# Two-layer image network on one core: router steps reordered and shortened, image loops written out

## What was changed

It has four parts.

1. The five loops (TensorE, ScalarE, VectorE, GpSimd, SP) are written out: `for n in range(...)` in place of `Fori`, so that all eight images are straight code with constants.
2. On ScalarE square, copy and factor of the second half go ahead of `a_windows(first)`; on TensorE windows of `first` goes behind var(1,1), and logits of `first` behind the router.
3. The router's top two are sought in the logits in PSUM. The weights come from one exponential e = exp(second - best) on 8 elements a row: 1 / (1 + e) and e / (1 + e). One-hot compare and product are done for both at once (128 elements a row).
4. On TensorE hidden 1 goes ahead of combine, the b2 term directly behind combine and projections (0,1), (0,2), and the other four projections up to (1,2) behind it; on ScalarE gelu 1 goes ahead of the copy of combine.

```diff
--- before.py
+++ after.py
@@ main_order @@
-              "router", ("hidden", 0), "start", "combine", ("hidden", 1)]
+              "router", ("hidden", 0), "start", ("hidden", 1), "combine"]
@@ table of projections @@
-PROJECTIONS_AFTER = {"router": [(0, 0)], "combine": [(0, 1), (0, 2)], ("hidden", 1): [(0, 3), (1, 0)],
-                     "start completed": [(1, 1), (1, 2)], ("expert", 0): [(1, 3)]}
+PROJECTIONS_AFTER = {"router": [(0, 0)], "combine": [(0, 1), (0, 2)],
+                     "start completed": [(0, 3), (1, 0), (1, 1), (1, 2)], ("expert", 0): [(1, 3)]}
@@ tensor, stages_b_to_d @@
                     if first is not None:
+                        if name == ("var", 1, 1):
+                            a_windows(first)
+                        if name == "router":
+                            a_logits(first)
                         for t, p in PROJECTIONS_AFTER.get(name, []):
                             a_project(first, t, p)
-                        if name == ("centred", 1, 1):
-                            a_windows(first)
-                        if name == ("var", 1, 1):
-                            a_logits(first)
...
-                    if name == ("hidden", 1):
+                    if name == "combine":
                         start_completed(n)
...
-            with pe.Fori(0, IMAGES - 2) as n:
+            for n in range(IMAGES - 2):
                 stages_b_to_d(n, n + 1, n + 2)
@@ scalar, stages_b_to_d @@
                 deviation(1, 0, n)
+                centred(1, 1, n)
+                deviation(1, 1, n)
                 if first is not None:
                     a_windows(first)
-                centred(1, 1, n)
-                deviation(1, 1, n)
 
                 act.wait_ge(rsub_ready, n + 1)
-                act.activation(PROBS, PROBS, ACT.Exp).then_inc(rexp_ready, 1)
+                act.activation(RSTAT[:, 1, :], RSTAT[:, 0, :], ACT.Exp).then_inc(rexp_ready, 1)
                 act.preload_act_table(ACT.Gelu)
...
                 gelu(0)
+                gelu(1)
                 evacuate("combine", n, combt_ready, lambda ps: act.activation(COMB_T[:], ps[0:EXPERTS, :], ACT.Copy))
-                gelu(1)
@@ vector, stages_b_to_d @@
-                over_e = [128, TT, EXPERTS]
-                link(dve.tensor_reduce(RSTAT[:, 0, :], logits, AX.X, ALU.max))
-                link(dve.tensor_tensor(PROBS, logits, RSTAT[:, 0, :].unsqueeze(2).broadcast_to(over_e), ALU.subtract))
-                dve.sem_inc(free, 1)
+                for t in range(TT):
+                    last = dve.max(BEST[:, t, :], logits[:, t, :])
+                link(last)
+                link(dve.tensor_tensor(RSTAT[:, 0, :], BEST[:, :, 1], BEST[:, :, 0], ALU.subtract))
                 dve.sem_inc(rsub_ready, 1)
-                dve.wait_ge(rexp_ready, n + 1)
-                link(dve.tensor_reduce(RSTAT[:, 1, :], PROBS, AX.X, ALU.add))
-                link(dve.reciprocal(RSTAT[:, 2, :], RSTAT[:, 1, :]))
-                link(dve.tensor_tensor(PROBS, PROBS, RSTAT[:, 2, :].unsqueeze(2).broadcast_to(over_e), ALU.mult))
                 fence(dve)
                 for t in range(TT):
-                    last = dve.max(BEST[:, t, :], PROBS[:, t, :])
+                    last = dve.max_index(BEST_AT[:, t, :], BEST[:, t, :], logits[:, t, :])
                 link(last)
-                fence(dve)
-                for t in range(TT):
-                    last = dve.max_index(BEST_AT[:, t, :], BEST[:, t, :], PROBS[:, t, :])
-                link(last)
-                link(dve.tensor_tensor(RSTAT[:, 0, :], BEST[:, :, 0], BEST[:, :, 1], ALU.add))
-                link(dve.tensor_scalar(RSTAT[:, 1, :], RSTAT[:, 0, :], 1e-12, None, ALU.max))
-                link(dve.reciprocal(RSTAT[:, 2, :], RSTAT[:, 1, :]))
-                dve.tensor_tensor(BEST_W, BEST[:, :, 0:2], RSTAT[:, 2, :].unsqueeze(2).broadcast_to([128, TT, 2]), ALU.mult)
+                dve.sem_inc(free, 1)
                 link(dve.tensor_copy(BEST_ATF, BEST_AT[:, :, 0:2]))
-                iota = w("iota").rearrange("p (t e) -> p t e", t=TT)
-                for k in range(2):
-                    last = dve.tensor_tensor(PICK[:, k], iota, BEST_ATF[:, :, k:k + 1].broadcast_to(over_e), ALU.is_equal)
-                link(last)
-                for k in range(2):
-                    last = dve.tensor_tensor(PICK[:, k], PICK[:, k], BEST_W[:, :, k:k + 1].broadcast_to(over_e), ALU.mult)
-                link(last)
+                over_k = [128, 2, TT, EXPERTS]
+                iota = w("iota").rearrange("p (t e) -> p t e", t=TT).unsqueeze(1).broadcast_to(over_k)
+                link(dve.tensor_tensor(PICK, iota, BEST_ATF.rearrange("p t k -> p k t").unsqueeze(3).broadcast_to(over_k),
+                                       ALU.is_equal))
+                dve.wait_ge(rexp_ready, n + 1)
+                link(dve.tensor_scalar(RSTAT[:, 2, :], RSTAT[:, 1, :], 1.0, 1e-12, ALU.add, ALU.max))
+                link(dve.reciprocal(BEST_W[:, :, 0], RSTAT[:, 2, :]))
+                link(dve.tensor_tensor(BEST_W[:, :, 1], RSTAT[:, 1, :], BEST_W[:, :, 0], ALU.mult))
+                link(dve.tensor_tensor(PICK, PICK, BEST_W.rearrange("p t k -> p k t").unsqueeze(3).broadcast_to(over_k),
+                                       ALU.mult))
                 link(dve.tensor_tensor(COMB, PICK[:, 0], PICK[:, 1], ALU.add))
...
@@ gpsimd, first_taps @@
-                    if k == TAPS_BESIDE_ATTENTION and not isinstance(m, int):
+                    if k == TAPS_BESIDE_ATTENTION and m > 1:
                         pool.wait_ge(comb_ready, m - 1)
```

More of the change, by code:

```diff
@@ L205 @@
 LATE_STEPS = 2
-LINKS_B = 67 - 4 - TT
+LINKS_B = 51
 def hybrid_layers(nc, x, x_by_window, packed, gains, out, table):
@@ L282, in hybrid_layers @@
         spare = PT[:, GROUPS + 1].rearrange("p t q -> p (t q)")
-        PROBS, BEST, BEST_AT, COMB, PICK = (
-            spare[:, i * TT * EXPERTS:(i + k) * TT * EXPERTS] for i, k in ((0, 1), (1, 1), (2, 1), (3, 1), (4, 2)))
-        PROBS, BEST, BEST_AT, COMB = (v.rearrange("p (t e) -> p t e", t=TT) for v in (PROBS, BEST, BEST_AT, COMB))
+        BEST, BEST_AT, COMB, PICK = (
+            spare[:, i * TT * EXPERTS:(i + k) * TT * EXPERTS] for i, k in ((1, 1), (2, 1), (3, 1), (4, 2)))
+        BEST, BEST_AT, COMB = (v.rearrange("p (t e) -> p t e", t=TT) for v in (BEST, BEST_AT, COMB))
         BEST_AT = BEST_AT.bitcast(U32)
@@ L430, in _ @@
             load_x(2)
-            with sp.Fori(0, IMAGES - 3) as n:
+            for n in range(IMAGES - 3):
                 image_traffic(n, n + 1, n + 2, n + 3)
@@ L896, in _ @@
             a_windows(1)
-            with act.Fori(0, IMAGES - 2) as n:
+            for n in range(IMAGES - 2):
                 stages_b_to_d(n, n + 1, n + 2)
@@ L1293, in _ @@
                 step()
-            with dve.Fori(0, IMAGES - 2) as n:
+            for n in range(IMAGES - 2):
                 stages_b_to_d(n, n + 1, n + 2)
@@ L1411, in _ @@
             window_stage(1)
-            with pool.Fori(0, IMAGES - 2) as n:
+            for n in range(IMAGES - 2):
                 window_stage(n + 2)
```

## The computation

```python
# layer 0, per image
x  = x + window_attention(x) + lepe_5x5(v)       # 256 windows of 2x2 pixels, each takes 4 of them as keys (top_k)
h1 = relu(dwconv_3x3(x @ w_fc1 * g + b))         # 512 hidden channels
x  = x + (h1 @ w_fc2 * g + b)
# layer 1, per image, tokens t [1024, 128]
t  = t + attention(layernorm(t))                 # 4 heads, scores times a distance mask, softmax
u  = layernorm(t)                                # the "tokens" of the mixture of experts
logits = u @ router_w.T                          # 8 experts
probs  = softmax(logits)
rw, re = top_k(probs, 2)
rw     = rw / max(rw.sum(), 1e-12)
combine[token, re] = rw                          # zero elsewhere
out = t + u + sum_e combine[:, e] * (gelu(u @ w1[e] + b1[e]) @ w2[e] + b2[e])
```

## Where the time went without the edit

| | |
|---|---|
| median of 3 runs | 1851.02 us (1848.04 to 1852.74) |
| the profiled execution, its own time | 1859.01 us |
| its span in the trace | 1857.2 us |
| granted clock of TensorE, mean of the span | 0.917 of full |
| TensorE matmul busy | 1587.7 us (85%) |
| GpSimd busy | 1248.7 us (67%) |
| VectorE busy | 1094.8 us (59%) |
| ScalarE busy | 899.8 us (48%) |

### Its profile

One profiled execution on the slowest core, in us unless ns is written; L12 is line 12 of the kernel. 1 busy time (PEld: TensorE's weight loads), 2 busy tenths in 40 slices (PEclk: granted clock), 3 DMA queues, 4 the chain that ended last, 5 costly groups with the idle time before them and its releaser, 6 DMA issues.

```text
span 1857.2 us, 45702 instructions
## 1 busy us (share of the span) xinstructions
PE 1587.7 (85%) x18240; PEld 1008.7 (54%) x18240; DVE 1094.8 (59%) x2429; ACT 899.8 (48%) x1217; POOL 1248.7 (67%) x709
## 2 busy tenths in 40 slices
PE   2903669999898999999898999999898999898987
PEld 1501335665475656665475646665475647664665
DVE  3492267655675657655675657655675667532754
ACT  0000128732595238732594248732694349633962
POOL 2598899669983899669984899669984898000000
PEclk9656789998899899998999899998999999898999
DMA  3301200021000300021000300021000300000000
GB/s 122 130 9 45 92 13 1 14 95 45 12 13 1 122 27 4 13 79 60 13 13 1 128 22 3 13 93 47 12 13 1 126 13 2 1 13 1 1 1 12
DMA packets 32308, 66.38 MB, mean 36 GB/s; under 512 B 6240, under 2 KB 19552, under 8 KB 31968
## 3 DMA queue, kind: packets, MB, share of 16 engines
q0 software_dynamic: 9216, 33.56, 5.1%
q1 hardware_dynamic: 22880, 29.80, 5.0%
HBM read 46.56 MB, written 12.58 MB: 32 GB/s over the span
## 4 chain that ended last, share of the span: by engine, by line
PE 67%; DVE 9%; ACT 8%; POOL 7%; issue 6%; SPq 1%; DMA 1%; DVEq 0%; ACTq 0%; POOLq 0%
PE psB L444 17%; PE psB L607 10%; PE psB L576 8%; PE psA L656 6%; PE psB L625 6%; PE psA L517 6%; PE psB L587 3%; ACT P L816 2%; ACT PT L824 2%; DVE STACKED L1185 2%; POOL PROD L1346 2%; POOL KV L1324 2%; PE psA L459 2%; PE psB L592 2%; POOL PROD L1365 1%
## 5 line engine op out<-in xcount | busy, mean ns | idle before, releaser
L1138 DVE CUSTOM_DVE_ANT_0 P<-psB,W 128x1024 f32<-128x1024 f32 x256 | 313.4, 1224 | 140.2 <-PE psB L444 112.0
L816 ACT ACTIVATE P<-P,NEGMAX 128x1024 f32<-128x1024 f32 x256 | 293.7, 1147 | 18.2 <-DVE NEGMAX L1146 16.9
L1324 POOL TENSOR_TENSOR KV<-KVSEL,Q 128x1024 f32<-128x1024 f32 x120 | 284.2, 2402 | 26.1 <-DVE KVSEL L1002 12.4
L607 PE MATMUL psB<-W,P 128*128 128x128 f32 x2048 | 282.2, 280 | 10.0 <-ACT P L816 8.6
L1365 POOL TENSOR_TENSOR PROD<-PROD 128x1024 f32<-128x1024 f32 x180 | 277.7, 1543 | 14.1
L607 PEld LDWEIGHTS psB<-W,P 128*128 128x128 f32 x2048 | 227.7, 142 | 78.3 <-issue 47.2
L824 ACT ACTIVATE PT<-psB 128x1024 f32<-128x1024 f32 x256 | 261.8, 1023 | 15.1 <-PE psB L607 11.5
L444 PE MATMUL psB<-TN,W 128*128 128x512 f32 (+1 forms) x512 | 253.6, 630 | 12.4 <-DVEq L1188 9.3
L1343 POOL TENSOR_SCALAR KVSEL<-V_PAD,W 128x1024 f32<-128x1024 f32 x98 | 115.1, 1175 | 187.9 <-DVEq L1249 140.7
L1346 POOL TENSOR_TENSOR PROD<-PROD,KVSEL 128x1024 f32<-128x1024 f32 x98 | 231.8, 2365 | 8.2
L444 PE MATMUL psB<-STACKED 96*128 96x512 f32 x512 | 190.0, 453 | 18.2 <-DVEq L1189 18.2
(11 more groups left out here) (130 smaller groups left out, 2207.5 us busy)
## 6 DMA issues: line engine op xcount, KB each, us to landing
window_table<-KV SPq DMA_DIRECT2D x8, 1024.0 KB, 4.0
X<-x_by_window_dram SPq DMA_DIRECT2D x8, 512.0 KB, 4.9
XLEPE<-P SPq DMA_DIRECT2D x128, 32.0 KB, 1.9
out_dram<-PT SPq DMA_DIRECT2D x8, 512.0 KB, 3.5
W<-packed_dram SPq DMA_DIRECT2D x1, 3714.5 KB, 11.5
PROD<-x_dram SPq DMA_DIRECT2D x7, 512.0 KB, 3.6
KVSEL<-window_table,CHOSEN POOLq DMA_INDIRECT x64, 6.4
FC<-packed_dram SPq DMA_DIRECT2D x8, 64.0 KB, 2.2
```

The source lines that it names most:

```text
L607: mm = pe.transpose(ps[:, t * 128:(t + 1) * 128], P[:, i % P_BUFFERS, t * 128:(t + 1) * 128], ident)
L816: act.activation(P[:, b, :], P[:, b, :], ACT.Exp, bias=NEGMAX[:, b, 1:2], accum_out=L[:, q, h:h + 1]).then_inc(p_ready, 1)
L1138: dve.tensor_tensor_reduce(P[:, b, :], ps[:], w("band", at, at + TOK), 1.0, -3.0e38, ALU.mult, ALU.max, NEGMAX[:, b, 0:1]).then_inc(free, 1)
L1324: pool.tensor_tensor(PRODUCTS[i % 2].rearrange("p (k c) -> p k c", c=C), KVSEL[:, t, keys, 0:C], Q[:, t, q, :].unsqueeze(1).broadcast_to([ ...
```

## Forecast, written ahead of the run

TensorE was taken to bound the kernel, with pauses and clock falls at loop returns. Gains 42.1 + 2.2 + 22.8 - 2.4 = 64.7 us took the profiled 1859.0 to 1794.3, for a median 1786 us; range 1773 to 1807.

## Measured

The kernel now needs 2.5% less time.

The changed kernel takes 1804.5 us (median of 4 runs, 1801.83 to 1806.0) against 1850.7 us. The ratio is 0.975, with a 95% interval of 0.9731 to 0.9768. It is faster, by 46.2 us where 64.7 were forecast; 1804.5 lies inside the range, near its slow end. The forecast's own range ended at 1796 us; the measured time lies in the stretch up to 1807 that was added for what lies between the forecast and rivals 1 and 2. That the range holds is due to this allowance, not to the sum.

The account below looks back on a forecast made before the run.

Parts of the forecast that it names:

- Rival 1: Router part gives nothing: TensorE's clock falls in new places, or VectorE, without its wait, sets the end; 1809 us, chance 0.14.
- Rival 2: At the loop returns only the pause goes and the clock falls anyway: 18.2 us instead of 42.1; 1810 us, chance 0.05.
- Loops: Writing loops out: five TensorE returns at 8.42 us, 42.1 us, plus 2.2 us for image 0's jump into the loop.
- elsewhere I put them at nothing: Register instructions between waits, outside the stretch from last expert row to V: removing them was counted as no gain.
- I take 8.42 because rows 3 and 6 are this very kernel doing it.: Last expert to V: each return costs 8.42 us, 53.49 at a return against 45.07 at the loop's exit into image 6.
- Image 0's 2.2 us: Issue time before the loop's first VectorE instruction in image 0, taken as the jump into the loop: 2.2 us gained.
- Square first and top two: Before and behind the router: router 3.2 us sooner, COMB another 1.8 us sooner, 5.0 us in all.
- In the new order I find no wait: TensorE, router to first expert: combine comes after COMB, and projections cover ScalarE's copies of combine and start.
- I take 18.0, a gain of 0.6 us: Router to first expert, images 0 to 5: 18.0 us if the same clock dip stays, 16.3 if the clock holds; before 18.6.
- images 6 and 7: Without projections, ScalarE's copy of combine stands bare before the b2 term: about 1.2 us lost each, -2.4 us.
- Rival 3: The pause is not the branch's, so writing out loops gives nothing; 1831 us, or 1830 by the 108 ns rule; chance 0.03.
- Rival 4: Slower: TensorE waits for instruction fetch in straight code, 3.64 us each time; four waits an image make 1903 us; chance 0.02.

Follow-up runs that it names:

- the looped trace with the factor in PSUM: Kernel before, loops kept; ScalarE writes the first layer norm's factor into PSUM, where VectorE's normalise reads it: 1842.8 us, ratio 0.9937.
- the old order: Changed kernel with hidden 1, combine, b2 term and projections on TensorE, and gelu 1 and combine's copy on ScalarE, ordered as before: 1795.5 us, ratio 0.9704.

## Review

### Why the prediction came out as it did

**Loops, right in the mechanism; the size is partly luck.** The pause, the clock's fall behind it and the exit as a model of straight code hold: behind every last expert the 384 matmuls take 12.3 us at 1.00, and in the changed kernel an interval without a slow row is 0.1 us from the exit's. The gain of 44.9 us without the collision is near the 44.3 forecast, but a return was priced in an execution 8 us above the median (8.42 us, against 7.4 in the looped trace with the factor in PSUM), and what else the straight code gives, put at nothing ("elsewhere I put them at nothing"), made up for it. Taking the profiled execution's gain off the median without asking whether its returns were longer than usual was a mistake of its own: it fits the 6.8 us between profiled executions and medians, though one trace of each kernel doesn't show it for before's median.

The Trainium skill, Advanced Engine Details and Errata, section Control Flow Timing, gives 108 ns for a compare-and-branch. As the whole price of a return this is refuted, as the earlier trace rows had it.

**The step that failed first: "I take 8.42 because rows 3 and 6 are this very kernel doing it."** One exit was taken for all. Without the pauses, VectorE reaches the first layer norm with no slack at `L1166`, on the heels of GpSimd's last product of keys. From there both come to the same place at nearly the same time: in the changed kernel GpSimd's second multiplication of values begins 0.28 us behind VectorE's second normalise in images 1, 2, 4, 5 and 6, and 0.04 us ahead of it in image 3. Who begins first decides between 0.69 and 4.2 us, and with TensorE's slower matmuls behind it an interval is 4.3 to 4.5 us longer, and V to the first scores 2 us more. At the old exit VectorE's second normalise came 1.2 us ahead. The stretch of the earlier trace rows showed that the reserve was used up, and I named only `L1166` as what would be late next, not the two-input instructions behind it. The Trainium skill, SBUF — State Buffer, section Who interferes with whom, says that a VectorE instruction with two SBUF inputs contends with a GpSimd instruction that reads SBUF, that a VectorE instruction with at most one doesn't (outside its two-port modes), and that the shared port pair is an exclusive lock. The traces agree: 4.18 us beside a GpSimd instruction of 3.68, and 0.69 in all 16 rows once one input is in PSUM.

**Image 0's 2.2 us were misread.** I took 2.20 us of "issue" in its chain for the jump into the loop. The straight kernel has the same stretch, and its chain says what it was:

```profile
233.15 1.12 DVE SUMS L1012
...
234.29 2.88 DVE S L1013
```

It is `L1013`, a two-input instruction on VectorE that takes 2.88 us beside GpSimd, after and before. The timeline of before has it around the 233.21 of the earlier trace rows:

```profile
233.03 2.88 DVE L1013 TENSOR_TENSOR S<-S,SUMS 128x512 f32<-128x512 f32 x1
```

Nothing was to be had there; V of image 0 even comes 1.7 us later than before (272.73 against 271.0).

**Square first and top two: right.** The router moved 3.2 us in image 4, of which 0.8 us are there with the loops alone (7.61 us). COMB moved 1.5 us more (forecast 1.8; before's chain holds 15 short instructions, not 14, which makes 0.25 us each). Reading PSUM cost 0.04 us for 8 `max` (0.68 against 0.64). Together they gave 21.9 us in the old order, where 22.8 were forecast for the whole router part. The Trainium skill, VectorE: DVE Perf Modes, section The TRN2 errata, has 58 cycles for SBUF and 120 for PSUM; that difference doesn't show in these rows.

**The second step that failed: "In the new order I find no wait" and "I take 18.0, a gain of 0.6 us".** The waits were right, near enough: 0.21 us for combine's copy in image 4 (0.5 in image 0). What failed is "if the same dip stays". It does in two images of six. With hidden 1 ahead of combine, the short matmuls (combine, projections, b2 term, projections) stand together, with no hidden step among them, and in four of six images the clock is granted at half a second time there. 18.0 us so became 19.2. I had set this aside as an end of the range for the router alone. The comparison should have been with the old order under the same early router, which needs 17.2 us, and not with the old kernel's 18.6: the 1.4 us came from COMB being early and from the loops being gone (0.5 us), not from the new order. For images 6 and 7 the sign was right (a loss), but the size was 1.2 us each against 2.9 and 4.3 us in the traces. In all, 9.0 us were lost (17.7 once normalise is out of the way, 1795.1 - 1777.4) where 1.2 were expected to be gained. That the order costs this is shown, and that it does so between the router and the first expert. Why is less sure. With the router early, the old order has 17.2 us at 0.90 in ten of its twelve images 0 to 5 (two kernels), and 18.9 at 0.82 in two. The new order has 17.5 to 21.2 us at 0.91 to 0.76 in eighteen (three kernels), and 0.3 to 0.8 us more even where the mean clock is 0.90 or 0.91. That the order of the short matmuls makes the clock fall was not tested apart.

**Rival 1** had both mechanisms ("the clock falls in new places", "VectorE, with no wait left") and was priced as if they took all of the router's gain. Each alone is worth about 9 us and both together 27.1, and the result lies 5 us from its 1809. Rivals 2, 3 and 4 are out: the clock stays at 1.00 behind the last expert, the loops give 35 to 45 us, and behind images 0 to 5 TensorE doesn't idle between the last expert and the next image's first taps.

### What to carry to other kernels

A loop's end on the bounding engine is priced by one place where the loop is left: the pause and the clock's fall behind it, 7 to 8.4 us here, and not the branch. Such a price holds for the execution in which it was read; if that one is slower than the median, so may be its returns. But before adding up such a gain for all turns, look for what follows an engine that loses its slack: of VectorE's instructions, those with two SBUF inputs, beside GpSimd's long ones; moving one input to PSUM took the wait away. And a reordering that removes waits can cost more than they did, here with stretches at half the clock that the old order mostly didn't have: measure it by itself.

### What was not expected of the hardware

- A VectorE instruction of 0.69 us took 4.18 us because a GpSimd instruction of 3.68 us had begun 0.04 us sooner. The choice falls differently from image to image and from kernel to kernel. It doesn't explain the spread of the runs: with it four runs of one kernel lie within 4.2 us and of another within 16, without it they lie within 4.4 to 13.4 us.
- The same 82 to 83 matmuls of the router part took 17.2, 18.0 or 19.2 us with hardly a wait, at a granted clock of 0.90, 0.91 and 0.82; at the first two the order makes the difference, not the mean clock.
- TensorE resumes 3.64 us after a taken branch in rows 2 (2.5 to 4.1 us over three looped kernels), VectorE 1.9 to 2.4 us; the bounding engine's is nearly all that counts (the four others together gave 4.1 us, with intervals that overlap).
